# The last ScalarE part of the state sum is transposed and added by PE, with five accumulating DMAs a sequence in place of six

**Trace summary.** How to read it: one execution, slowest core, us unless ns; L and a number is a source line. 1 busy time by engine, 2 the same in 40 slices (tenths; PEclk the granted TensorE clock), 3 DMA queues, 4 the chain that set the end, 5 groups by cost and what they waited for, 6 DMA issues and landing times.

```text
span 3137.8 us, 51573 instructions
## 1 busy us (share of the span) xinstructions
PE 2904.7 (93%) x17120; PEld 2316.2 (74%) x17120; DVE 2594.4 (83%) x3632; ACT 2023.5 (64%) x3299; POOL 1977.8 (63%) x2050
## 2 busy tenths in 40 slices
PE   6899999999999899989989779999999999999998
PEld 3677777777777777777777658888888888888886
DVE  3999999999999999999999976777777777777765
ACT  4878887888788788778878534444444444444443
POOL 1778788787878877787886534444444444444444
PEclk8999999999999999999999889999999999999999
DMA  1233333323333342333323330000000000000000
GB/s 45 55 65 78 68 75 75 82 61 75 75 74 69 75 86 57 75 75 70 73 65 78 85 109 14 21 21 21 21 21 21 21 21 21 20 18 16 24 14 21
DMA packets 67297, 161.36 MB, mean 51 GB/s; under 512 B 4128, under 2 KB 53536, under 8 KB 54240
## 3 DMA queue, kind: packets, MB, share of 16 engines
q0 software_dynamic: 13824, 100.67, 16.2%
q1 hardware_dynamic: 53216, 57.41, 5.7%
HBM read 40.62 MB, written 16.78 MB: 18 GB/s over the span
## 4 chain that ended last, share of the span: by engine, by line
PE 62%; POOL 10%; DVE 9%; issue 7%; ACT 5%; DMA 1%; POOLq 0%; DVEq 0%; ACTq 0%
PE bx_ps L1609 19%; PE side L730 9%; PE bx_ps L735 8%; PE ht_ps L735 8%; POOL v L379 5%; PE ht_ps L1609 5%; PE side L1613 5%; PE bx_ps L1613 4%; DVE h L661 3%; PE side L821 2%; POOL delta L327 1%; ACT tap L444 1%; DVE y_acc L647 1%; POOL work_b L329 1%; POOL part_sum L366 1%
## 5 line engine op out<-in xcount | busy, mean ns | idle before, releaser
L661 DVE TENSOR_TENSOR_SCAN h<-da,bx_ps 128x512 f32<-128x512 f32 x1024 | 1222.1, 1208 | 112.0 <-PE ht_ps L735 59.5
L379 POOL TENSOR_SCALAR v<-u_t,bc 128x512 f32<-128x512 f32 x1024 | 711.9, 789 | 248.4 <-PE bx_ps L735 184.7
L1227 POOL TENSOR_TENSOR f_aw<-f_a,f_rw_all 128x512 f32<-128x512 f32 x256 | 336.9, 1316 | 656.4 <-DVE f_a L1561 373.1
L735 PE MATMUL ht_ps<-ident,h 128*128 128x128 f32 x4096 | 641.0, 280 | 73.6 <-DVE y_acc L647 48.5
L522 ACT ACTIVATE da<-delta,a_neg 128x512 f32<-128x512 f32 x1024 | 699.7, 719 | 4.9 <-DVE h L661 4.7
L735 PEld LDWEIGHTS bx_ps<-ident,v 128*128 128x128 f32 x4096 | 499.0, 145 | 274.2 <-issue 138.8
L735 PE MATMUL bx_ps<-ident,v 128*128 128x128 f32 x4096 | 639.4, 280 | 42.5 <-POOL v L379 42.5
L735 PEld LDWEIGHTS ht_ps<-ident,h 128*128 128x128 f32 x4096 | 477.1, 144 | 120.7 <-DVE h L661 59.3
L1567 DVE TENSOR_TENSOR f_a_parts<-f_a,f_a_parts 128x512 fp32r<-128x512 f32 x256 | 248.1, 969 | 218.8 <-ACT f_a_parts L1341 218.6
L647 DVE SCALAR_TENSOR_TENSOR y_acc<-ht_ps,bc,y_acc 128x512 f32<-128x512 f32 x512 | 371.6, 726 | 1.7 <-PE ht_ps L735 1.6
L540 ACT ACTIVATE part<-ht_ps,bc 128x512 f32<-128x512 f32 x384 | 262.2, 683 | 129.2 <-PE ht_ps L735 124.5
(11 more groups left out here) (190 smaller groups left out, 4647.4 us busy)
## 6 DMA issues: line engine op xcount, KB each, us to landing
part_sum<-part POOLq DMA_DIRECT2D x96, 1024.0 KB, 7.1
xs<-in_x SPq DMA_DIRECT2D x16, 512.0 KB, 8.5
xr<-in_x SPq DMA_DIRECT2D x16, 512.0 KB, 3.9
x_between<-xr SPq DMA_DIRECT2D x16, 512.0 KB, 2.9
f_xg<-x_between SPq DMA_DIRECT2D x16, 512.0 KB, 3.9
f_xr<-x_between SPq DMA_DIRECT2D x16, 512.0 KB, 4.8
out<-f_o SPq DMA_DIRECT2D x16, 512.0 KB, 2.9
w_in<-in_w_in SPq DMA_DIRECT2D x1, 1024.0 KB, 5.9
```

Of the source, the lines that this page charges most:

```text
L379: nc.gpsimd.tensor_scalar(v[:, n % 2, j], u_t[:, par, j], bc[:, par, j, n:n + 1], 1.0, ALU.mult, ALU.mult).then_inc(v_ready, 1)
L661: nc.vector.tensor_tensor_scan(h[:, n % 2, i], da[:, n % 2, i], bx_ps[i][:, :], 0.0, ALU.mult, ALU.add).then_inc(scan_done, 1)
L735: last = nc.tensor.transpose(out[:, i * P:(i + 1) * P], b, ident[:, :])
L1227: nc.gpsimd.tensor_tensor(aw[:, k], a[:, k], rw_all[par][:, k], ALU.mult).then_inc(aw_step, 1)
```

**Old kernel.**

| | before |
|---|---|
| time, median of 3 (lowest to highest) | 3139.98 us (3137.35 to 3146.97) |
| time of the profiled execution | 3139.97 us |
| its span | 3137.8 us |
| PE busy | 2904.7 us (93%) |
| VectorE busy | 2594.4 us (83%) |
| ScalarE busy | 2023.5 us (64%) |
| GpSimd busy | 1977.8 us (63%) |
| `part_sum<-part` DMAs | 96, 1024.0 KB each, 7.1 us to landing |

**Reference program.**

```python
# Mamba: d_inner 512, d_state 16, dt_rank 64, 4 taps
xc, z = split(layernorm(x) @ W_in.T)
xc = silu(causal_depthwise_conv(xc, conv_w) + conv_b)
delta, Bm, Cm = split(xc @ W_x.T)
delta = softplus(delta @ W_dt.T + b_dt)
h[t] = exp(delta * A) * h[t-1] + delta * Bm * xc          # for each of 16 states
y = einsum('bldn,bln->bld', hs, Cm) + Dp * xc             # the sum over the 16 states
x = x + layernorm((y * silu(z)) @ W_out.T)
# FFN: F = 1024, 8 experts of rank 16, top 2
weight = normalised top-2 of softmax(x @ gate_w.T)
act[e] = silu(x @ w_gate.T + 2 x A1[e] B1[e]) * (x @ w_up.T + 2 x A3[e] B3[e])
out = (sum_e weight[e] act[e]) @ w_down.T + 2 sum_e weight[e] act[e] A2[e] B2[e]
x = x + layernorm(out)
```

**Change tried.** The last of the six parts stays in its `part` buffer; PE transposes it too, as a third operand that accumulates onto the other two (16 more 128x128 transposes a sequence), and five DMAs are left. Buffers of `part` are chosen by `k % 2`. Many positions q are moved by a few steps. In the first sequence, z is computed at the same late positions as in the others, and B and C later. At the transition, base products of the first FFN group, the splits, the last residual, its reciprocal roots and its store take another order.

```diff
+HELD = len(LATER) - 1
-SUM_AT = (6, 9, 11, 12, 14, 16)
+SUM_AT = (6, 9, 11, 12, 14)
-YS, PS, SUMS = DC * (NS - TURNS), DC * TURNS, len(LATER)
+YS, PS, SUMS = DC * (NS - TURNS), DC * TURNS, HELD
...
-    X_IN, Z_IN = ((10, 13, 16, 20), (49, 52, 56, 59))
-    OUT = (18, 19, 22, 24, 26, 27, 28, 29)
+    X_IN, Z_IN = ((10, 13, 16, 20), (49, 52, 56, 58))
+    OUT = (18, 19, 22, 23, 25, 26, 27, 28)
-    BC_IN = (38, 40, 41, 43)
-    U_FLIP = (45, 47, 51, 54)
+    BC_IN = (37, 39, 40, 42)
+    U_FLIP = (45, 48, 51, 54)
-    XN_COPY, IN_COPY = ((2, 3), 1)
+    XN_COPY, IN_COPY = ((4, 5), 1)
-    RSTD, RSTD2 = (48, 40)
+    RSTD, RSTD2 = (46, 39)
-    DELTA = (45, 48, 51, 57)
-    STATS, NORM = ((28, 31, 33, 35), (53, 55, 57, 62))
-    STATS2 = (27, 28, 31, 36)
+    DELTA = (43, 46, 49, 52)
+    STATS, NORM = ((30, 33, 35, 37), (53, 55, 57, 62))
+    STATS2 = (27, 28, 31, 35)
...
-    def z_at(s, c):
-        return Z_IN[c] if s > 0 else X_IN[-1] + MC * (c + 1)
+    def bc_at(s):
+        return BC_IN if s > 0 else (DT[0] + 1, DT[1] + 1, DT[2] + 1, DT[2] + 2)
+    def o_bank(s, j):
+        return 0 if s == SEQS - 1 and j >= 2 else 1
...
-            for k, turn in enumerate(LATER):
+            for k, turn in enumerate(LATER[:HELD]):
...
-                    nc.gpsimd.dma_start(part_sum[:, :, :], part[:, (SUMS * m + k) % 2], accum_op=ALU.add).then_inc(part_added, 16)
+                    nc.gpsimd.dma_start(part_sum[:, :, :], part[:, k % 2], accum_op=ALU.add).then_inc(part_added, 16)
...   (ScalarE, writing a part)
-                to = part[:, (SUMS * m + k) % 2, i]
-                if begun(SUMS * m + k - 1):
-                    act.wait_ge(part_added, 16 * (SUMS * m + k - 1))
+                to = part[:, k % 2, i]
+                if k % 2 == HELD % 2 and k < 2:
+                    if begun(DC * m):
+                        act.wait_ge(acc_tp, DC * m)
+                elif begun(SUMS * m + max(0, k - 1)):
+                    act.wait_ge(part_added, 16 * (SUMS * m + max(0, k - 1)))
...   (VectorE, after the last sequence)
+        split(FIRST_SPLIT[0])
         for q in range(Y1[-1] + 1):
             tail(SEQS - 1, 1, q)
+        for name in FIRST_SPLIT[1:]:
+            split(name)
         early(101)
-        for name in FIRST_SPLIT:
-            split(name)
...   (PE, ACC_FLIP)
                 pe.wait_ge(part_added, 16 * SUMS * (s + 1))
+                pe.wait_ge(part_ready, PS * (s + 1))
...
-                for k, acc in enumerate((y_acc, part_sum)):
+                for k, acc in enumerate((y_acc, part_sum, part[:, HELD % 2])):
                     for j in range(TT):
                         last = nc.tensor.matmul(side[:, c % 2, j * P:(j + 1) * P], acc[:, j, c * P:(c + 1) * P],
-                                                ident[:, :], is_transpose=True, start=k == 0 and j == 0, stop=k == 1,
+                                                ident[:, :], is_transpose=True, start=k == 0 and j == 0, stop=k == 2,
...   (PE, after the last sequence)
-        for q in range(PIECES):
+        for q in range(ACC_FLIP[-1] + 1):
+            tail(SEQS - 1, 1, q)
+        first_base()
+        for q in range(ACC_FLIP[-1] + 1, PIECES):
             tail(SEQS - 1, 1, q)
...
-EARLY_SPLIT = ("w_h", "a2")
+EARLY_SPLIT = ("w_h",)
-LAST_SPLIT = ("w_down",)
+LAST_SPLIT = ("w_down", "a2")
...   (GpSimd in the FFN's first group: the last residual, until now ahead of the FFN)
+                if m == 0 and f == 2:
+                    last_residual()
...   (ScalarE there: the reciprocal roots of the last layernorm, until now in the last tail)
                 if f == 2:
                     nc.scalar.preload_act_table_set("natural_log_exp_and_others")
+                    if m == 0:
+                        last_roots()
...   (the last store of x2, until now ahead of the FFN, goes behind the first load of its main loop)
+            if m == 0:
+                last_store()
```

More of the change, by code:

```diff
@@ L264, in x_bank, with bc_copy_at @@
         return c % 2 if s == 0 else 0
-    def z_at(s, c):
-        return Z_IN[c] if s > 0 else X_IN[-1] + MC * (c + 1)
+    def bc_at(s):
+        return BC_IN if s > 0 else (DT[0] + 1, DT[1] + 1, DT[2] + 1, DT[2] + 2)
+    def bc_copy_at(s):
+        return BC_COPY if s > 0 else DT[3]
+    def o_bank(s, j):
+        return 0 if s == SEQS - 1 and j >= 2 else 1
     def x_taken(s, c):
@@ L301, in sync, with last_store @@
         sp.dma_start(xr[:, :, :], x_v[SEQS - 1]).then_inc(xr_loaded, 16)
[L302 to L305, removed]
+        def last_store():
+            sp.wait_ge(x2_ready, SEQS)
+            sp.dma_start(x2_v[SEQS - 1], xr[:, :, :]).then_inc(x2_stored, 16)
+            sp.wait_ge(x2_stored, 16 * SEQS)
+        run(last_store)
     def gpsimd(pool, ffn):
@@ L407, in gpsimd, with last_residual @@
             tail(SEQS - 1, 1, q)
-        for q in range(DC * NS):
-            residual(SEQS - 1, q)
-        run()
+        def last_residual():
+            for q in range(DC * NS):
+                residual(SEQS - 1, q)
+        run(last_residual)
     def scalar(act, ffn):
@@ L447, in prep @@
                                          scale=conv_w[:, c, TAPS - 1:TAPS]).then_inc(tap_ready, 1)
-                if q == z_at(s, c) + IN_COPY:
+                if q == Z_IN[c] + IN_COPY:
                     if begun(DC * (s - 2) + c + 1):
@@ L452, in prep @@
                     act.wait_ge(zin_done, DC * s + c + 1)
-                    nc.scalar.activation(zs[:, par, c], side[:, x_bank(s, c)], ACT.Copy).then_inc(z_raw_ready, 1)
+                    nc.scalar.activation(zs[:, par, c], side[:, 0], ACT.Copy).then_inc(z_raw_ready, 1)
             if q == SILU:
@@ L464, in prep @@
                 nc.scalar.activation(dt_raw[:, :], side[0:DTR, 0], ACT.Copy).then_inc(dt_raw_ready, 1)
-            if q == BC_COPY:
+            if q == bc_copy_at(s):
                 if begun(UNITS * (s - 1)):
@@ L507, in tail, with roots @@
                 act.wait_ge(oproj_done, 2 * s + k + 1)
[L508 to L514, removed]
+                nc.scalar.activation(o[:, 2 * k:2 * k + 2].rearrange("p j d -> p (j d)"), side[:, o_bank(s, 2 * k)],
+                                     ACT.Copy).then_inc(o_ready, 1)
+            if q == RSTD2 and s < SEQS - 1:
+                roots(s)
+        def roots(s):
+            act.wait_ge(mv2_done, TT * (s + 1))
+            nc.scalar.activation(lnv2[:, :], mv2[:, :, 1], ACT.Ln, bias=eps[:, 0:1]).then_inc(lnv2_done, 1)
+            act.wait_ge(lnv2_done, s + 1)
+            nc.scalar.activation(rstd2[:, :], lnv2[:, :], ACT.Exp, scale=-0.5).then_inc(rstd2_done, 1)
         def decay(m, par, n, i):
@@ L596, in scalar @@
                     split(name)
-        run()
+        run(lambda: roots(SEQS - 1))
     def vector(dve, ffn):
@@ L726, in tensor @@
     def tensor(pe, ffn):
-        early, side_free, run = ffn(pe)
+        early, side_free, first_base, run = ffn(pe)
         def mm(out, lhs, rhs, start, stop):
@@ L761, in prep @@
                         last.then_inc(xin_done, 1)
-                e = q - z_at(s, c)
+                e = q - Z_IN[c]
                 if e == 0:
[L764 to L769, removed]
+                    pe.wait_ge(relu_ready, DC * (s + 1))
+                    if begun(DC * s + c):
+                        pe.wait_ge(z_raw_ready, DC * s + c)
                 if e in range(MC):
-                    last = mm(side[:, x_bank(s, c)], w_in[:, e, DI + c * P:DI + (c + 1) * P], xn_t[:, e], e == 0, e == MC - 1)
+                    last = mm(side[:, 0], w_in[:, e, DI + c * P:DI + (c + 1) * P], xn_t[:, e], e == 0, e == MC - 1)
                     if e == MC - 1:
@@ L776, in prep @@
                 pe.wait_ge(xc_ready, s + 1)
-                if s == 0:
-                    pe.wait_ge(z_raw_ready, DC)
                 last = mm(side[0:DTR, 0], w_x[:, c, 0:DTR], xc[:, par, c], c == 0, c == DC - 1)
@@ L781, in prep @@
                     last.then_inc(dtr_done, 1)
-            if q in BC_IN:
-                j = BC_IN.index(q)
+            if q in bc_at(s):
+                j = bc_at(s).index(q)
                 if begun(2 * (s - 1)):
@@ L828, in tail @@
                 pe.wait_ge(y1_done, DC * (s + 1))
-                if j >= 2:
+                if j >= 2 and s < SEQS - 1:
                     pe.wait_ge(o_ready, 2 * s + 1)
                 for c in (2 * half, 2 * half + 1):
-                    last = mm(side[:, 1, (j % 2) * DM:(j % 2 + 1) * DM], g[:, c, j * P:(j + 1) * P],
+                    last = mm(side[:, o_bank(s, j), (j % 2) * DM:(j % 2 + 1) * DM], g[:, c, j * P:(j + 1) * P],
                               w_out[:, c], c == 0, c == DC - 1)
@@ L1086, in ffn_phase @@
     NORM, NORM_OUT = 13, 6
-    CONSTANTS, CONSTANTS_OUT, SPLIT_EARLY = 15, 29, (28, 29)
+    CONSTANTS, CONSTANTS_OUT, SPLIT_EARLY = 15, 29, (28,)
     NORMALISE = (24, 25, 26, 27)
@@ L1146, in begin, with main @@
             load("w_down")
-        def main(m, par, edge):
```

(24 more changed lines are left out.)

**Predicted.** PE and VectorE were taken to alternate as the limit in the first phase's steady part. From 3140 us, +8 in the inner sequences, -13 at the transition and -5 in the prologue gave 3130 us, range 3108 to 3150 us.

**Effect.** Run time went down by 0.86%.

| | before | after |
|---|---|---|
| time, median (lowest to highest) | 3138.66 us (3137.34 to 3146.97, 4 runs) | 3110.93 us (3110.07 to 3114.84, 4 runs) |
| ratio to before, 95% interval | | 0.9914 (0.9902 to 0.9927) |
| profiled execution; its span | 3139.97 us; 3137.8 us | 3114.84 us; 3113.0 us |
| PE busy | 2904.7 us | 2910.5 us |
| VectorE busy | 2594.4 us | 2597.3 us |

The kernel became 27.7 us faster. The profiled execution after is the longest of its four runs, so its span is only 24.8 us shorter. The engines' busy times hardly moved: the gain lies in idle time.

A forecast was written before the change was run, and what follows sets the result against it.

The forecast's parts named there:

- inner sequences: Steady first phase: 16 more transposes against a 1.03 us PE wait removed, +0.5 us net a sequence, +8 us over 15.
- transition: End of first phase: sixth DMA no longer waited for, about 8 us won; reordered work fills gaps, 5 us; together -13 us.
- prologue: Before the first scan: z products and their copies leave the path to it, -5 us.
- the half that was priced: Inner sequences: third operand adds about 1.75 us of PE, removed DMA wait saves 1.03 us; +0.5 us net a sequence.
- The stretch that was read: Around one flip: VectorE busy 19.76 us, PE 15.80 in the 20 us before; VectorE 17.17 in the next 20 us.
- The way to the other side: PE bounds every sequence: +26 us, prologue nothing, transition -13 us, 3153 us; chance of slower by over 0.3%: 0.18.

**Why the prediction had the direction and a third of the size.**

The prediction was 3130 us: 8 us lost in the inner sequences, 13 us won at the transition, 5 us won in the prologue. The measured time is 3110.9 us, 27.7 us below the kernel before, inside the stated range of 3108 to 3150 us and near its lower edge.

**The main cause.** The gain has two large parts. The first is at the end of the first phase: the sixth DMA is no longer waited for bare, PE's standing still shrinks from 10.42 to 1.01 us, and the whole transition is 13.9 us shorter in the traces. With the DMA change alone put on the kernel before, the transition is 11.2 us shorter and the kernel takes 3128.0 us. The second is the moved positions, above all those of GpSimd's `delta` and `u`: with all moved positions put back the kernel takes 3119.4 us, with these four alone put back 3129.2 us, against 3110.9. With these four late, PE stands still for 1.13 us in a period, waiting for `u`, and VectorE's scan for 1.25 us. The prologue adds 3.0 us by the traces.

By the medians the kernel before lost 10.6 us with the DMA change alone, 8.6 us more with the late z and the new order at the transition added, and 8.5 us more with the moved positions. In the changed kernel the early z costs 3.6 us and the old order nothing, so about 5 us of the middle step stays open.

**Inner sequences: the step that failed.** The prediction counted +0.5 us a sequence, +8 us in all, and said that the moved positions might shift this either way. The inner periods became 9.3 us shorter, so the term was 17 us off, nearly all of the miss of 19 us. Its two halves fared differently. The size of the half that was priced, a third operand for a DMA, was right: PE's 1.75 us became 0.56 us of period, 7.9 us over 14 periods, seen with all else of the change in place and six DMAs in place of five. Its working was right by luck in part. It took off a 1.03 us wait of PE for the sixth DMA in each sequence, and in the kernel before this wait was there only at seven flips, from 947 to 1610 us. With the DMA change alone the first six periods became 0.5 us longer and the last eight 0.4 us shorter each, nothing in sum. What was left at zero was the moved positions, which brought 8.7 us on the five-DMA kernel, and 17.2 us together with the late z and the new order on the kernel with six DMAs (1518.3 against 1535.5 us). The trace before had a row for this term, a wait of PE for GpSimd's `u` in each sequence (here from 619.3 to 838.1 us, two sequences: total, times, longest), and it was not used.

```profile
PE side L735 <- POOL work_b L329: 1.8, 2, 0.9
```

**The stretch that was read was not typical.** The prediction's 20 us stretches lay around the flip at 947 us, where the clock was granted in full and PE waited 1.03 us for the sixth DMA. At the seven flips before it the granted clock was 0.79 (over 8 us) and this wait 0.20 us at most. What went with the fall of the clock depended on its place. Early, it came ahead of the flip, while VectorE set the pace (from 719 to 724 us VectorE was busy 4.82 of 5 us and PE 3.19), and these periods were no longer than 109.5 us; with the clock at 1.00, but the third operand in the flip, they were 109.8. At the flips at 1167 and 1498 us it came within the flip, behind the wait for the DMA. There the kernel before had its longest periods, 111.2 and 111.3 us. The flips at 1058 and 1389 us had the same wait with the clock at 1.00, and periods of 110.0 and 109.9 us. VectorE's rows show the difference, one wait for the flip's transposes at 1058 us and two at 1167 us.

```profile
1057.59 0.75 DVE L622 SCALAR_TENSOR_TENSOR work_a<-xc_zs,d_skip,side 128x512 f32<-128x512 f32 x1 [1.31 <-PE side L821]
...
1167.60 0.75 DVE L622 SCALAR_TENSOR_TENSOR work_a<-xc_zs,d_skip,side 128x512 f32<-128x512 f32 x1 [1.22 <-PE side L821]
...
1170.70 0.75 DVE L622 SCALAR_TENSOR_TENSOR work_a<-xc_zs,d_skip,side 128x512 f32<-128x512 f32 x1 [1.00 <-PE side L821]
```

**Transition.** -13 us was forecast and -13.9 us measured, a near hit by luck, since the parts were others. The forecast had 8 us for the DMA and 5 us for the new order of base product, splits, residual and roots. The DMA alone is worth 9.2 to 11.2 us, since the third operand cost nothing there: 48 transposes took 5.62 us at a granted clock of 1.00, 32 had taken 6.39 us at 0.57. The rest of the change brought 4.7 us there (with six DMAs and all else changed the transition took 145.5 us against 150.2). Of that the new order gave 0.8 us, and nothing in the whole: with the old order the kernel takes 3110.87 us. The moved positions gave 1.4 us there; the rest stays open.

**Prologue.** -5 us was forecast; the first flip came 3.0 us earlier, and with z early again the median rose by 3.6 us, with overlapping intervals. The mechanism, z off the path to the first scan, is borne out by the starts of the first scan in eight traces: 68.3 to 70.3 us with z early, 63.4 to 66.9 us with z late. Its size is known only roughly, as the five kernels with z late differ by 3.5 us among themselves.

**The way to the other side.** It supposed that PE bounds every sequence, so that 1.75 us is paid each time and the sum is 3153 us. PE's full price was paid nowhere: added to the kernel before, in place of the sixth DMA, the third operand cost nothing in sum, in the changed one a third of its PE time.

The Trainium skill, in PSUM — Partial Sum Buffer, section Engine vs sequencer instructions, says that the queues of VectorE, ScalarE and GpSimd are strict FIFOs and that matmuls start and complete in program order. The traces agree: with the late positions GpSimd's `u` came only behind a `v` that took 2.81 us and that PE needed later than `u`, and PE's next scan inputs stood behind the transpose that waited for it.

The Trainium skill, in DMA: Bandwidth & Descriptors, section SWDGE vs HWDGE vs iDMA, says that an accumulating DMA can be issued from GpSimd only. No run here tried another engine; here all of them, 96 before and 80 after, were GpSimd's.

**What to carry to other kernels.**

When a diff changes the program positions of small pieces of work beside its headline, price each moved piece as a change of its own: look up who waits for its result in the steady state, and whether the producer reaches its new place before the consumer reaches its own. Here the moved positions were worth 8.5 us, and four of them cost 18.3 us when put back alone. The headline, one DMA fewer a sequence, was worth 10.6 us on the kernel before and 3.9 us on top of the rest. Here the DMA that sums partial results cost most where the pipeline ends and nothing was left to hide it (10.42 us of standing still); there, a third operand on PE (1.75 us) was cheaper than the wait.

**What was not expected of the hardware.**

- A DMA wait taken away at the end of a stage gave back more than its own length less the new work: PE's transposes right after it ran at the higher of its two clocks. 32 transposes behind a 10.42 us wait took 6.39 us at a granted clock of 0.57, 48 behind a 1.01 us wait 5.62 us at 1.00.
- The same fall of the clock went with about 1.3 us of longer period in one place and with none in another. Ahead of a flip, while VectorE set the pace (from 719 to 729 us PE was granted 0.90 and 0.76 of its clock), the period was 109.5 us. Within the flips at 1167 and 1498 us VectorE waited for the transposes a second time, and the periods were 111.2 and 111.3 us in place of 110.0 and 109.9.
- Gains of moved positions do not add up. All positions put back cost 8.5 us, one group of them alone 18.3 us.
